# Three-term products in the first cross attention and a later rounding of the inner norm

## The diff under test

Three things. (1) In `l0x`, `wq`, `wo`, the normed x and the turned output are split into a float32r high part and a bf16 low part, and the query and output projections use `split_matmul`. ScalarE makes the high parts of `wq`, xn and the output, VectorE the low parts; GpSimd makes both parts of `wo`. (2) In `l2f`, ScalarE's rounding of the inner norm (`xn_high`) is a step of its own, one or more projections later than VectorE's step (`xn`) that feeds it. VectorE's steps keep their places. (3) ScalarE loads the exp/ln table directly after the sixth Gelu of a pass and not when the scores' step begins.

```diff
+        if WIDE:
+            wq_high, wq_low = wq, s.sb("wq_low", [P, KD, A], BF16)
+            wo_high, wo_low = wo, s.sb("wo_low", [P, NC, D], BF16)
+            xn_high, xn_low = s.sb("xn_high", [P, KD, T]), s.sb("xn_low", [P, KD, T], BF16)
+            oT_low = s.sb("outT_low", [P, NC, T], BF16)
+            flat = otok[:, :, :].rearrange("p t n -> p (t n)")
+            wq_raw = flat[:, 0:KD * A].rearrange("p (k n) -> p k n", k=KD)
+            wo_raw = flat[:, KD * A:KD * A + NC * D].rearrange("p (k n) -> p k n", k=NC)
...
+            @block.gpsimd
+            def _(pool):
+                unit = K.one[:, 0:1].rearrange("p (k n) -> p k n", k=1).broadcast_to([P, NC, D])
+                pool.wait_ge(loaded.sem, n_loads[0])
+                pool.tensor_tensor(wo_high[:, :, :].bitcast(F32R), wo_raw, unit, ALU.mult).then_inc(wo_high_ready.sem, 1)
+                pool.wait_ge(wo_high_ready.sem, 1)
+                pool.tensor_tensor(wo_low[:, :, :], wo_raw, wo_high[:, :, :], ALU.subtract).then_inc(wo_split.sem, 1)
...
+                        if WIDE:
+                            pe.wait_ge(wq_split.sem, 1)
+                    if WIDE:
+                        pe.wait_ge(xn_split.sem, xn_split.at(b, 1))
                 if c >= 2:
                     pe.wait_ge(q_taken.sem, q_taken.at(b, c - 1))
+                columns = slice(c * P, (c + 1) * P)
                 for k in range(KD):
-                    ins = pe.matmul(ps[:, 2 + c % 2, :], wq[:, k, c * P:(c + 1) * P], ln.xn[:, k, :],
-                                    start=k == 0, stop=k == KD - 1)
...
+                        ins = split_matmul(pe, ps[:, 2 + c % 2, :], (wq_high[:, k, columns], wq_low[:, k, columns]),
+                                           (xn_high[:, k, :], xn_low[:, k, :]), start=k == 0, stop=k == KD - 1)
...
-                    ins = pe.matmul(ps[:, Y_BANKS[m], :], wo[:, c, m * P:(m + 1) * P], oT[:, c, :],
-                                    start=c == 0, stop=c == NC - 1)
+                        ins = split_matmul(pe, ps[:, Y_BANKS[m], :], (wo_high[:, c, columns], wo_low[:, c, columns]),
+                                           (oT[:, c, :], oT_low[:, c, :]), start=c == 0, stop=c == NC - 1)
...
                     ln.dve_scale(dve, b)
+                    if WIDE:
+                        if b == 0:
+                            dve.wait_ge(wq_high_ready.sem, 1)
+                            dve.tensor_tensor(wq_low[:, :, :], wq_raw, wq_high[:, :, :], ALU.subtract).then_inc(wq_split.sem, 1)
+                        dve.wait_ge(xn_high_ready.sem, xn_high_ready.at(b, 1))
+                        dve.tensor_tensor(xn_low[:, :, :], ln.xn[:, :, :], xn_high[:, :, :], ALU.subtract).then_inc(xn_split.sem, 1)
+                elif what == "turn" and WIDE:
+                    c = at[0]
+                    dve.wait_ge(ot_high.sem, ot_high.at(b, c + 1))
+                    dve.tensor_tensor(oT_low[:, c, :], ps[:, 2 + c % 2, :], oT[:, c, :], ALU.subtract).then_inc(ot_taken.sem, 1)
...
-                    act.activation(oT[:, c, :], ps[:, 2 + c % 2, :], ACT.Copy).then_inc(ot_taken.sem, 1)
+                    act.activation(oT[:, c, :].bitcast(F32R), ps[:, 2 + c % 2, :], ACT.Copy).then_inc(ot_high.sem, 1)
...
+                elif what == "scale" and WIDE:
+                    act.wait_ge(ln.xn_ready.sem, ln.xn_ready.at(b, 1))
+                    act.activation(xn_high[:, :, :].bitcast(F32R), ln.xn[:, :, :], ACT.Copy).then_inc(xn_high_ready.sem, 1)
                 elif what == "val_in":
+                    if WIDE and b == 0:
+                        act.wait_ge(wq_loaded.sem, 16)
+                        act.activation(wq_high[:, :, :].bitcast(F32R), wq_raw, ACT.Copy).then_inc(wq_high_ready.sem, 1)
                     val_in(b)
                 elif what == "query" and not biased:
                     c = at[0]
@@ -1348,11 +1401,12 @@
 
 
             if not qkv:
-                order = ["mean", "var", ("xn", 0), ("xn", 1), ("xn_low", 0), ("xn_low", 1), ("up", 0)]
+                order = ["mean", "var", ("xn", 0), ("xn", 1), ("xn_high", 0), ("xn_high", 1), ("xn_low", 0), ("xn_low", 1), ("up", 0)]
                 for f in range(1, NF):
                     order += [("up", f), ("down", f - 1)]
                 return order + [("down", NF - 1)]
-            between = {(0, 2): ["mean"], (0, 4): ["var"], (0, 5): [("xn", 0)], (1, 0): [("xn", 1)], (1, 1): [("xn_low", 0)], (1, 2): [("xn_low", 1)], (1, 4): [("up", 0)],
+            between = {(0, 2): ["mean"], (0, 4): ["var"], (0, 5): [("xn", 0)], (1, 0): [("xn_high", 0), ("xn", 1)], (1, 1): [("xn_high", 1), ("xn_low", 0)],
+                       (1, 2): [("xn_low", 1)], (1, 4): [("up", 0)],
                        (2, 0): [("up", 1)], (2, 1): [("down", 0)], (2, 3): [("up", 2)], (2, 4): [("down", 1)],
                        (3, 0): [("up", 3)], (3, 1): [("down", 2)], (3, 3): [("up", 4)],
                        (3, 5): [("down", 3), ("up", 5), ("down", 4)]}
@@ -1988,7 +2042,7 @@
                         ln.act_squares(act, it)
                     elif name == "var":
                         ln.act_rstd(act, it)
-                    elif name == "xn":
+                    elif name == "xn_high":
                         k = at[0]
                         act.wait_ge(scaled.sem, scaled.at(it, k + 1))
                         act.activation(xn[:, k, :].bitcast(F32R), ln.xc[:, k, :], ACT.Identity, bias=gb[:, 1, k:k + 1])\
@@ -2001,7 +2055,9 @@
                             act.wait_ge(g_ready.sem, g_ready.at(it, f))
                         act.activation(gate[0:rows, :], ps[0:rows, 0, :], ACT.Gelu, bias=b1[0:rows, 1, f:f + 1])\
                             .then_inc(gate_ready.sem, 1)
-                        gelu_last = True
+                        gelu_last = f < NF - 1
+                        if not gelu_last:
+                            act.preload_act_table_set("natural_log_exp_and_others")
                     elif name == "scores":
                         if gelu_last:
                             act.preload_act_table_set("natural_log_exp_and_others")
```

More of the change, by code:

```diff
@@ L203, in cross_attention @@
         hid = s.sb("hid", [P, HF, T]) if ffn else None
+        if WIDE:
[6 more added lines that the diff above has]
+            wo_raw = flat[:, KD * A:KD * A + NC * D].rearrange("p (k n) -> p k n", k=NC)
+        else:
+            wq_raw, wo_raw = wq, wo
+        wq_high_ready, wq_split, wo_high_ready, wo_split = s.sig("wq_high_ready"), s.sig("wq_split"), s.sig("wo_high_ready"), s.sig("wo_split")
+        xn_high_ready, xn_split, ot_high = s.sig("xn_high_ready"), s.sig("xn_split"), s.sig("outT_high_ready", NC)
         qTu = qT[:, :, :, :].bitcast(BF16).rearrange("p u c (t half) -> p u c t half", half=2)[:, :, :, :, 1]
@@ L313, in _ @@
                 load_vector(b1[:, :], w["b1"])
-            sp.dma_start(wq[:, :, :], w["wq"].rearrange("(k p) n -> p k n", p=P)).then_inc(wq_loaded.sem, 16)
+            sp.dma_start(wq_raw[:, :, :], w["wq"].rearrange("(k p) n -> p k n", p=P)).then_inc(wq_loaded.sem, 16)
             sp.dma_start(wv[:, 0, :], w["wv"][0:P, :]).then_inc(wv_loaded.sem, 16)
@@ L320, in _ @@
             else:
-                load(wo[:, :, :], w["wo"].rearrange("(k p) n -> p k n", p=P))
+                load(wo_raw[:, :, :], w["wo"].rearrange("(k p) n -> p k n", p=P))
             sp.wait_ge(wk_loaded.sem, 32)
@@ L364, in query @@
                         pe.wait_ge(k_taken.sem, KF)
+                        if WIDE:
+                            pe.wait_ge(wq_split.sem, 1)
+                    if WIDE:
+                        pe.wait_ge(xn_split.sem, xn_split.at(b, 1))
                 if c >= 2:
                     pe.wait_ge(q_taken.sem, q_taken.at(b, c - 1))
+                columns = slice(c * P, (c + 1) * P)
                 for k in range(KD):
-                    ins = pe.matmul(ps[:, 2 + c % 2, :], wq[:, k, c * P:(c + 1) * P], ln.xn[:, k, :],
-                                    start=k == 0, stop=k == KD - 1)
+                    if WIDE:
+                        ins = split_matmul(pe, ps[:, 2 + c % 2, :], (wq_high[:, k, columns], wq_low[:, k, columns]),
+                                           (xn_high[:, k, :], xn_low[:, k, :]), start=k == 0, stop=k == KD - 1)
+                    else:
+                        ins = pe.matmul(ps[:, 2 + c % 2, :], wq[:, k, columns], ln.xn[:, k, :], start=k == 0, stop=k == KD - 1)
                 ins.then_inc(q_ready.sem, 1)
@@ L437, in out @@
                     pe.wait_ge(loaded.sem, n_loads[0])
+                    if WIDE:
+                        pe.wait_ge(wo_split.sem, 1)
                 pe.wait_ge(ot_taken.sem, ot_taken.at(b, c + 1))
                 for m in range(KD):
-                    ins = pe.matmul(ps[:, Y_BANKS[m], :], wo[:, c, m * P:(m + 1) * P], oT[:, c, :],
-                                    start=c == 0, stop=c == NC - 1)
+                    columns = slice(m * P, (m + 1) * P)
+                    if WIDE:
```

(6 more changed lines are left out.)

## What the kernel has to compute

```python
x = x + _L0_xattn_ref(_layernorm(x), ctx_768, w_q, w_k, w_v, w_out, b_out)   # q = xn @ w_q (256 -> 1024); ... out @ w_out (1024 -> 256)
...
# the sixth layer
for i in range(DEPTH):                                                       # DEPTH = 6
    x = attn_layer(shift_tokens(x), Wqkv[i], q_scale[i], k_scale[i], Wo[i]) + x
    x = ffn_layer(shift_tokens(x), ln_g[i], ln_b[i], W1[i], b1[i], W2[i], b2[i]) + x
...
def ffn_layer(x, g, bln, W1, b1, W2, b2):
    mu = x.mean(-1, keepdims=True)
    var = ((x - mu) ** 2).mean(-1, keepdims=True)
    xn = (x - mu) / jnp.sqrt(var + 1e-05) * g + bln
    hg = xn @ W1 + b1
    a, gate = jnp.split(hg, 2, -1)
    return a * jax.nn.gelu(gate, approximate=False) @ W2 + b2
```

## Baseline

| what | number |
| --- | --- |
| median time | 4269.78 us |
| the profiled execution: time, span | 4272.7 us, 4270.9 us |
| TensorE matmul busy | 3926.1 us (92%) |
| VectorE, ScalarE, GpSimd busy | 2666.7 (62%), 2083.6 (49%), 1267.8 us (30%) |
| mean granted TensorE clock | 0.968 of full speed |
| `l0x`, 55 to 107 us: TensorE busy | 48.78 of 52 us |
| `l0x`, 150 to 280 us: TensorE, VectorE, ScalarE busy | 122.12, 39.39, 35.99 of 130 us |
| next layer: ScalarE copy of 128x1024 to float32r (L2317) | 1039 ns |
| next layer: VectorE subtract of 128x1024 to bf16 (L2284) | 1225 ns |
| next layer: the same two for 128x2048 (L2314, L2287) | 1892, 2286 ns |

### Profiler output for the unedited kernel

The page is one execution under the profiler, slowest core; times in us unless marked ns, Lnnn a source line. Parts: engine busy times, 40 slices in busy tenths (PEclk is TensorE's granted clock), DMA queues, the critical chain, the costliest instruction groups (busy, mean ns, idle before and its releaser), DMA issues. The chain is left out here.

```text
span 4270.9 us, 69854 instructions
## 1 busy us (share of the span) xinstructions
PE 3926.1 (92%) x27388; PEld 2099.6 (49%) x27388; DVE 2666.7 (62%) x4492; ACT 2083.6 (49%) x5405; POOL 1267.8 (30%) x1054
## 2 busy tenths in 40 slices
PE   8988889897999999999999999999999999997988
PEld 3543444353555555554555555555555555553543
DVE  2334458526776776777776776777776776674432
ACT  2222222225556656665556656665556556661232
POOL 0012000004422652355522652355432552330000
PEclk9999999898999999999999999999999999998899
DMA  2000000003000210011000210011000210010000
GB/s 64 1 23 1 13 20 1 20 1 98 23 16 16 61 33 14 19 51 43 25 16 19 58 33 14 18 53 42 24 17 17 58 33 14 19 38 13 0 23 20
DMA packets 70825, 114.53 MB, mean 27 GB/s; under 512 B 21676, under 2 KB 41320, under 8 KB 70248
## 3 DMA queue, kind: packets, MB, share of 16 engines
q1 hardware_dynamic: 70504, 110.11, 9.3%
HBM read 61.85 MB, written 4.19 MB: 15 GB/s over the span
## 5 line engine op out<-in xcount | busy, mean ns | idle before, releaser
L1879 POOL TENSOR_TENSOR l2f_by_token<-l2f_by_token,l2f_sin_part 128x512 f32<-128x512 f32 x384 | 509.7, 1328 | 1702.9 <-DVE l2f_sin_part L1701 1702.9
L41 PE MATMUL l2f_ps<-l2f_wqkv,l2f_xs 128*128 128x512 f32 x1152 | 688.3, 597 | 88.6 <-DVE l2f_sin_part L1701 83.1
L1957 ACT ACTIVATE l2f_by_token<-l2f_ps,l2f_neg_max 128x128 f32<-128x128 f32 x1536 | 548.9, 419 | 33.6 <-DVE l2f_neg_max L1709 33.4
L42 PE MATMUL l2f_ps<-l2f_wqkv_low,l2f_xs 128*128 128x512 bf16 x1152 | 459.6, 399 | 0.0
L43 PE MATMUL l2f_ps<-l2f_wqkv,l2f_xs_low 128*128 128x512 bf16 x1152 | 457.7, 397 | 0.0
L1885 POOL TENSOR_TENSOR l2f_by_token<-l2f_by_token,l2f_rnorm 128x512 f32<-128x512 f32 x384 | 388.4, 1043 | 193.5 <-ACT l2f_rnorm L1935 193.5
L1697 DVE TENSOR_TENSOR l2f_by_token<-l2f_ps,l2f_rotary 128x512 f32<-128x512 f32 x384 | 263.4, 686 | 256.1 <-ACT l2f_qk_squares L1924 252.1
L1924 ACT ACTIVATE l2f_qk_squares<-l2f_ps 128x512 f32<-128x512 f32 x384 | 224.4, 591 | 376.5 <-PE l2f_ps L43 376.5
L1957 ACT ACTIVATION_READ_ACCUMULATOR l2f_by_token<-l2f_ps,l2f_neg_max 128x1 f32 x1536 | 382.0, 258 | 0.0
L1559 PE MATMUL l2f_ps<-l2f_qT,l2f_wo 128*128 128x512 f32 x768 | 378.4, 615 | 0.0
L42 PE MATMUL l2f_ps<-l2f_lows,l2f_w 128*128 128x512 bf16 (+2 forms) x864 | 341.6, 395 | 0.0
(11 more groups left out here) (439 smaller groups left out, 7351.8 us busy)
## 6 DMA issues: line engine op xcount, KB each, us to landing
l2f_v_by_window<-l2f_v_by_window SPq DMA_DIRECT2D x168, 256.0 KB, 3.1
l2f_by_token<-in_L_ffn_Wqkv SPq DMA_DIRECT2D x72, 256.0 KB, 2.9
l2f_by_token<-in_L_ffn_W SPq DMA_DIRECT2D x36, 256.0 KB, 2.9
l2f_wo<-in_L_ffn_Wo SPq DMA_DIRECT2D x6, 1024.0 KB, 5.6
l2f_rotary<-in_rotary SPq DMA_DIRECT2D x6, 512.0 KB, 3.7
x<-in_xT SPq DMA_DIRECT2D x2, 1024.0 KB, 6.5
l0f_w<-in_L_ffn_W SPq DMA_DIRECT2D x2, 1024.0 KB, 5.9
l1f_weights<-in_L_ffn_w SPq DMA_DIRECT2D x2, 1024.0 KB, 6.1
```

Source lines behind the costliest of these rows:

```text
L41: pe.matmul(out, weights[0].bitcast(F32R), moving[0].bitcast(F32R), start=start, stop=False)
L42: pe.matmul(out, upper(weights[0]), moving[1], start=False, stop=False)
L1879: pool.tensor_tensor(part, part, tsn[:, n % 2, :], ALU.add).then_inc(rope_ready.sem, 1)
L1957: ins = act.activation(prob[:, p % 2, (a2 * NT + t) * P:(a2 * NT + t + 1) * P], ps[:, h % 4, t * P:(t + 1) * P], ACT.Exp, bias=negmax[:, h ...
```

## Expected

It took the first cross attention as bound by TensorE and the sixth layer's gaps as waits of a chain ScalarE, VectorE, PSUM bank, TensorE. 4270 - 8 - 53 = 4209 us, range 4175 to 4248 us.

## On the chip

Change in run time: -1.4%.

The kernel after takes 4213.41 us (median of 4 runs, 4207.67 to 4222.58) against 4270.89 us for the kernel before in the same rounds: ratio 0.9861, 95% interval 0.9835 to 0.9888, or 59 us less (48 to 70). The profiled execution of after is its slowest run, span 4220.8 us; that of before is near its median, span 4270.9 us.

What follows compares the result with a forecast made beforehand.

Steps and rivals of the forecast that it cites:

- The chain from ScalarE's order to TensorE: Sixth layer: with the rounding later, ScalarE squares at once; 1.9 us in each of 23 overlapped passes, 44 us.
- its way to slower: Sixth layer gains nothing behind GpSimd and the low part, cross attention's waits outgrow its saving: near 4285 us; slower 0.03.
- The clock: Sixth layer: TensorE falls less to the lower clock, up to 0.8 us more a pass.
- the three-term products: First cross attention, query and output projections: at most 22 us go, some 13 us given back, 8 to 9 us remain.
- The table load: ScalarE's moved exp/ln table load: was hidden and stays so, with no term in the sum.
- The sum of the two forecasts: Whole kernel: 8 us from the first cross attention and 53 us from the sixth layer, giving 4209 us.

## Looking back

### Why the prediction was right

**The main cause.** Most of the gain of 59 us comes from one thing: in the sixth layer ScalarE's two roundings of the inner norm no longer stand ahead of the squares of projections that TensorE has already finished. With that reordering alone the kernel took 4215.9 us against 4276.6 us on the same chip (ratio 0.987, 0.982 to 0.993), and the sixth layer took 2739.2 us between its first and last rotation, against 2738.5 us with the whole change and 2797.5 us before; the two kernels with the old order and one other change each took 2791.1 and 2800.0 us. The Trainium skill says it as a rule, in "PSUM — Partial Sum Buffer", section "Engine vs sequencer instructions": ScalarE's, VectorE's and GpSimd's queues are strict FIFO. The traces agree: before, ScalarE stood idle for 3.49 us with two finished projections waiting for their squares; with the second rounding moved it stood idle for 3.00 us at the same rounding, the squares were done, and the kernel was 46 us faster (ratio 0.9892, 0.9840 to 0.9945).

**The chain from ScalarE's order to TensorE.** The prediction read it as: late squares, so a late rotation on VectorE, so a PSUM bank freed late, so TensorE waits 2.60 us. That was right. (The sines are VectorE's last reading of the bank.) The prediction held that TensorE would gain 1.9 us so in each of 23 passes. Its waits for the sines fell from 83.1 to 31.4 us, 2.25 us a pass. But its idle time as a whole fell by only 31.2 us, 1.36 us a pass: the term is too large as a net one, because a new wait came. VectorE now ends its low part of the norm 1.08 us after TensorE is ready for the feed-forward product (25.0 us over 23 passes; before, 1.9 us in 4 passes, just those in which its clock did not fall). In one pass with such a fall before, and in the same one now, counted from the product behind TensorE's long wait, TensorE was ready for the feed-forward product after 3.3 us before and after 2.1 us now, with the faster clock; VectorE's low part ended after 2.5 us before and 3.1 us now, its two operations taking 2.66 us instead of 2.05 us. The prediction named a loss behind the low part only as its way to slower, and its sum had no term for it.

**The clock.** The prediction allowed for up to 0.8 us a pass, and took 0.4 us, for TensorE falling less to its lower clock. TensorE's busy time fell by 27.8 us, 1.21 us a pass: nearly half of the gain. In 8.5 us around the waits of one pass the granted clock was 0.80 before, part of it at 1.2 GHz, and 1.00 (2.4 GHz) after. In that pass TensorE had waited 0.74 us, until 1234.54 us, and then 2.60 us, until 1239.23 us; with the second rounding moved it waited 0.75 and 1.24 us at the same places and stayed at 2.4 GHz. The fall did not follow every such wait: TensorE waited 2.60 us in all 23 passes before, and the clock around that wait was below 1.00 in 19 of them; with both roundings moved, or only the second, it was 1.00 in all 23. The two errors, 0.5 us too much in the waits and 0.8 us too little in the clock, nearly cancel, and that is luck: 2.3 us a pass was forecast and 2.56 us measured, 53 and 59 us.

**The first cross attention.** The prediction took 8 us for the three-term products: 22 us less work on TensorE, from a distance of 0.69 us between products instead of 0.86 us (two plain records 0.43 us apart, as the weight loads at 61.24, 61.67 and 62.10 us show), and 13 us given back in waits for the parts. Alone they made the kernel 9 us faster (ratio 0.9979, 0.9960 to 0.9998), and 12.3 us of waits were given back: 5.8 us before the first queries of two sequences, 2.7 us at the score shift, 3.8 us at the output projection. The step was right as far as so wide an interval can tell. The profiled execution of the whole change hides it: it ran some 10 us at the lower clock near its start, and its next layer began to multiply 5.7 us later than before the change, where the three terms alone had it begin 7.9 us earlier. It is 9 us above its kernel's median; that these two things are the reason is likely and not shown. The sum of the two forecasts, 4209 us, lies 4 us from the median of 4213.4 us.

**The table load.** It was called hidden, and was: moved alone it changed the time by a ratio of 0.9987 (0.9972 to 1.0003), and the wait before the first exponentials grew by 28.9 us, about the length of the loads that had filled it (23 of 1.28 us).

### What to carry to other kernels

When an engine works through a list in order, a step that waits for another engine should stand behind the steps whose inputs are already there; ask of every wait not how long it is but what lies behind it in that queue. A wait of some 2.6 us on TensorE cost itself and, in 19 of 23 passes here, slow products after it, so price it with the clock that the rows show after such a wait, in more passes than one. And before a few microseconds in one trace are explained, look whether a second execution shows them: one profiled run here suggested that the three-term products lose time, and ten runs said that they win, by 1 to 17 us.

### What the runs showed of the hardware

**Who starts first on VectorE and GpSimd.** The layer after the first cross attention is the same code in all kernels: VectorE makes low parts with two inputs in SBUF while GpSimd splits the second weight matrix. In before (timeline) VectorE was first by 0.13 us:

```profile
301.71 2.29 DVE L2287 TENSOR_TENSOR l0f_w_low<-l0f_w,l0f_w_high 128x2048 bf16<-128x2048 f32 x1
301.84 5.62 POOL L2132 TENSOR_TENSOR l0f_w_high<-l0f_w,one 128x2048 fp32r<-128x2048 f32 x1 [301.39 <-DMA l0f_w<-in_L_ffn_W]
```

In after GpSimd's wait for its weights ended at 298.54 us, and it was ahead of VectorE by 0.28 us:

```profile
298.54 3.60 POOL L2188 TENSOR_TENSOR l0f_w_high<-l0f_w,one 128x2048 fp32r<-128x2048 f32 x1 [260.15 <-DMA l0f_w<-in_L_ffn_W]
298.82 4.40 DVE L2340 TENSOR_TENSOR l0f_xn_low<-l0f_squares,l0f_xn_high 128x1024 bf16<-128x1024 f32 x1 [1.52 <-ACT l0f_xn_high L2373]
302.22 5.36 POOL L2190 TENSOR_TENSOR l0f_w_low<-l0f_w,l0f_w_high 128x2048 bf16<-128x2048 f32 x1
303.14 6.58 DVE L2343 TENSOR_TENSOR l0f_w_low<-l0f_w,l0f_w_high 128x2048 bf16<-128x2048 f32 x1
...
309.87 0.77 PE L41 MATMUL l0f_ps<-l0f_xn_high,l0f_w_high 128*128 128x512 f32 x1 [9.08 <-DVE l0f_w_low L2343]
```

VectorE's two operations, 1.23 and 2.29 us before, take 4.40 and 6.58 us, and TensorE's wait grows from 2.49 to 9.08 us. The Trainium skill has the rule in "SBUF — State Buffer", section "SBUF: two separate sides": the two engines' shared port pair is an exclusive lock, taken by whoever starts first for the whole instruction, against a VectorE operation with two SBUF inputs too. The rows fit it: 3.60 and 5.62 us are GpSimd's same split without and with a wait for VectorE's 2.29 us. In the profiled executions of before and of the four kernels with only a part of the change VectorE was first and kept its 2.29 us; only that of after shows the other order. It was not forced in a run of its own, so what it is worth in the median is not known.

**The clock in equal code.** Two executions with the same code, and nearly the same waits of TensorE from 60 to 100 us (9.0 and 8.6 us), had granted clocks of 1.00 and 0.74 between 80 and 100 us. Inside one execution it is the same: in before, TensorE waits 0.74 or 0.75 and then 2.60 us in every pass, and the clock around the second wait is 0.80 in one pass and 1.00 in another (columns: stretch, length, busy time of each engine with its instructions, granted clock, DMA share, GB/s):

```profile
1234.00:1242.50 8.50, 5.36 (x19) 2.80 (x20) 7.23 (x10) 2.92 (x6) 5.01 (x5) 0.80 0.01 1
1955.00:1963.50 8.50, 4.90 (x24) 2.66 (x24) 7.23 (x10) 4.25 (x8) 5.00 (x5) 1.00 0.00 0
```

It was below 1.00 in 19 of 23 passes of before, and in 15 of 23 with the three-term products alone, whose sixth layer is the same code. That layer took 2797.5 us (first to last rotation) with 19 falls and 2791.1 us with 15, TensorE's busy time 2651.1 and 2645.0 us: 6.1 us less over four falls fewer, which gives an estimate of 1.5 us for each fall. It fits the 27.8 us of busy time that the new order gave back with 19 falls fewer.
